# Routing by separate affinity products in four groups, expert weights fetched by ScalarE's queue, and four outer products made among the expert slots

**Profile.** The page is one execution under the profiler, slowest core; times in us unless marked ns, Lnnn a source line. Parts: engine busy times, 40 slices in busy tenths (PEclk is TensorE's granted clock), DMA queues, the critical chain, the costliest instruction groups (busy, mean ns, idle before and its releaser), DMA issues.

```text
span 266.2 us, 5187 instructions
## 1 busy us (share of the span) xinstructions
PE 215.6 (81%) x1245; PEld 159.1 (60%) x1245; DVE 199.5 (75%) x453; ACT 98.5 (37%) x281; POOL 146.1 (55%) x148
## 2 busy tenths in 40 slices
PE   5978898600088999999898977599999999999992
PEld 5734456500078999998887876255565565565552
DVE  5968945968426889975554645399999999999894
ACT  1376787438236445554343432011111211112110
POOL 3005377777101445444443346978888788888740
PEclk9999999955559999999999999999999999999996
DMA  7791011124525675646565660190010000010011
GB/s 208 204 304 72 23 50 50 54 91 120 164 65 141 185 177 180 182 144 176 166 175 143 167 176 24 51 262 25 20 30 23 21 29 20 22 30 21 20 30 42
DMA packets 29820, 27.18 MB, mean 102 GB/s; under 512 B 3736, under 2 KB 22611, under 8 KB 29792
## 3 DMA queue, kind: packets, MB, share of 16 engines
q1 hardware_dynamic: 26848, 22.37, 30.9%
q0 software_dynamic: 2272, 4.25, 4.8%
q10 hardware_dynamic: 672, 0.23, 0.4%
HBM read 19.96 MB, written 7.34 MB: 103 GB/s over the span
## 4 chain that ended last, share of the span: by engine, by line
PE 51%; DVE 24%; POOL 8%; issue 8%; DMA 6%; ACT 1%; SPq 1%; DVEq 0%; POOLq 0%
PE bank L594 14%; PE bank L557 12%; PE bank L603 11%; DVE m L853 6%; DVE attn L860 6%; POOL expert_rows L283 5%; PE bank L494 4%; PE bank L554 3%; DMA w1s<-in_L_ffn_w 2%; DVE row L701 2%; DVE st L669 2%; PE bank L586 2%; PE bank L545 2%; DMA xin<-in_L_attn_x 2%; DMA expert_rows<-row,pos_i 1%
## 5 line engine op out<-in xcount | busy, mean ns | idle before, releaser
L303 POOL DMA_INDIRECT token_gates<-gate,rows x39 | 38.3, 983 | 61.5 <-ACT gate L458 57.9
L293 POOL TENSOR_TENSOR kv<-proj 128x1024 f32<-128x1024 f32 x32 | 62.4, 1951 | 15.0 <-PE bank L557 14.4
L557 PE MATMUL bank<-kv,tri 128*128 128x512 f32 x128 | 63.1, 595 | 4.2 <-POOL kv L293 4.2
L283 POOL DMA_INDIRECT expert_rows<-row,pos_i x32 | 32.0, 1000 | 32.8 <-issue 32.5
L594 PE MATMUL bank<-xlT,w1s 128*128 128x128 f32 x312 | 45.2, 290 | 5.5 <-issue 4.4
L853 DVE TENSOR_TENSOR m<-bank,proj 128x1024 f32<-128x1024 f32 x32 | 39.1, 1221 | 10.3 <-PE bank L557 10.2
L594 PEld LDWEIGHTS bank<-xlT,w1s 128*128 128x128 f32 x312 | 39.5, 198 | 10.0 <-issue 8.2
L874 DVE TENSOR_TENSOR hT<-bank,nb_sb 128x512 f32<-128x512 f32 x39 | 27.0, 692 | 24.6 <-PE bank L594 24.0
L603 PE MATMUL bank<-w_sb,hT 128*128 x312 | 42.1, 279 | 0.2 <-DVE hT L874 0.2
L603 PEld LDWEIGHTS bank<-w_sb,hT 128*128 128x128 f32 x312 | 38.7, 195 | 0.5 <-issue 0.4
L860 DVE TENSOR_REDUCE attn<-m 128x128 f32<-128x1024 f32 x32 | 38.8, 1211 | 0.3
(11 more groups left out here) (134 smaller groups left out, 285.6 us busy)
## 6 DMA issues: line engine op xcount, KB each, us to landing
w1s<-in_L_ffn_w SPq DMA_DIRECT2D x39, 256.0 KB, 2.8
rows<-expert_rows SPq DMA_DIRECT2D x39, 65.5 KB, 2.3
xin<-in_L_attn_x SPq DMA_DIRECT2D x4, 512.0 KB, 6.5
row<-token_gates SPq DMA_DIRECT2D x8, 256.0 KB, 5.3
out_dram<-xin SPq DMA_DIRECT2D x32, 64.0 KB, 1.5
token_gates<-gate,rows POOLq DMA_INDIRECT x39, 3.0
expert_rows<-pad_rows SPq DMA_DIRECT2D x8, 65.5 KB, 2.2
b_all<-in_L_ffn_b SPq DMA_DIRECT2D x1, 512.0 KB, 10.5
```

The costliest lines, as they stand in the source:

```text
L283: g.indirect_dma_start(table[:, :], bass.IndirectOffsetOnAxis(ap=pos_i[:, n:n + 1], axis=0), row[:, n, :], None).then_inc(scat_in, 16)
L293: g.tensor_tensor(kv[:, n % 2, :].rearrange("p (h e d) -> p h e d", d=DH, h=H), k3.unsqueeze(2).to_broadcast([P, H, DH, DH]), v3.unsqueeze ...
L303: g.indirect_dma_start(gates[:, :], bass.IndirectOffsetOnAxis(ap=rows[:, s % RL, RID:RID + 1].bitcast(I32), axis=0), gate[:, s % RG, :], N ...
L557: return t.matmul(prefix[:, n % 2, half * BANK:(half + 1) * BANK], tri[:, :], kv[:, n % 2, half * BANK:(half + 1) * BANK], start=True, sto ...
```

**Old kernel.**

| engine | busy us | share of the span |
|---|---|---|
| TensorE, matmul | 215.6 | 81% |
| VectorE | 199.5 | 75% |
| ScalarE | 98.5 | 37% |
| GpSimd | 146.1 | 55% |

**Computes.**

```python
xn = _layernorm(x)                                   # x: 8 sequences x 512 tokens x 128
# linear attention, 16 heads of 8, no softmax
q, k = _l2norm(heads(xn @ Wq)), _l2norm(heads(xn @ Wk))
v, beta = heads(xn @ Wv), _sigmoid(xn @ Wb + bb)
scores = einsum('blhd,bthd->bhlt', q, k) * beta[..., None] * tril
s = einsum('bhlt,bthe->blhe', scores, v).reshape(B, L, 128) @ Wo
# one of 8 experts for each token
aff = xn @ centroids.T
eid = argmax(aff)
alpha = _sigmoid(sum(xn * centroids[eid]))
xln = _layernorm(xn) * ln_g[eid] + ln_b[eid]
ffn = relu(xln @ w1[eid] + b1[eid]) @ w2[eid] + b2[eid]     # 128 -> 512 -> 128
g = _silu(xn + alpha * ffn)
out = x + s * g
```

**Change tried.** The affinities leave the projection and become small products of their own, one for each tile, which follow the transposes of a group; the projections of that group come behind them, and the routing works on affinities in PSUM. Norms and routing use the same four groups (4, 8, 12, 8 tiles), and x is loaded by these groups. The links of VectorE's dependent small operations are filled with statistics or normalisations of later tiles. SyncE fetches the first four w1, and ScalarE's queue the others. TensorE waits for all scatters and makes 24 dummy products before the first slot. The outer products have four buffers, and GpSimd makes the first four behind the gates of slots 24, 27, 30 and 33. The products with Wo lag behind attention by up to six tiles at first.

```diff
-PW = CA + E
+PW = CB + H
+KB = 4
+OUTERS_FROM = 24
+RANKS_BEHIND = (1, 2, 3, 2)
+AB = 6
+OUTPUTS_TILL = [0, 0, 0, 0, 0, 0, 2, 4] + list(range(6, NT - 1))
-NORM_GROUPS = (slice(0, 2 * TPS), slice(2 * TPS, 4 * TPS), slice(4 * TPS, NT))
-PLACE_GROUPS = (slice(0, TPS), slice(TPS, 3 * TPS), slice(3 * TPS, 6 * TPS), slice(6 * TPS, NT))
+GROUPS = (slice(0, TPS), slice(TPS, 3 * TPS), slice(3 * TPS, 6 * TPS), slice(6 * TPS, NT))
...
@@ SyncE
-            for s in range(2 * WR):
-                load_rows(s)
-            for s in range(WR, SLOTS):
-                load_w1(s)
-                if s + WR < SLOTS:
-                    load_rows(s + WR)
+            for s in range(SLOTS):
+                load_rows(s, first_rows[s] if s < 4 else row_of(s))
...
@@ GpSimd
             for s in range(SLOTS):
                 write(s)
-                if s >= SLOTS - 2:
-                    outer_product(s - (SLOTS - 2))
+                if s >= OUTERS_FROM and s % 3 == 0 and (s - OUTERS_FROM) // 3 < KB:
+                    outer_product((s - OUTERS_FROM) // 3)
...
@@ ScalarE
+            for i, n in enumerate(GROUPS):
+                for k in range(n.start, n.stop):
+                    out_xT(k)
+                if i + 1 < len(GROUPS):
+                    rough_scales(i + 1)
+                for k in range(n.start, n.stop):
+                    out_proj(k)
+                    if k == n.start + 1:
+                        gates_of_tokens(i)
...
+            def load_w1(s, e):
+                act.wait_ge(hT_ps_ok, s - WR + 1)
+                act.dma_start(w1s[s % WR][:, :], w1[bass.ds(e, 1), :, :].rearrange("o d f -> d (o f)")).then_inc(w1_in[s % WR], 16)
...
                     e = expert_of(s + 3)
+                    if s + 3 >= WR:
+                        load_w1(s + 3, e)
...
@@ TensorE
+            for i, group in enumerate(GROUPS):
+                turn_xn(group.start)
+                turn_xn(group.start + 1)
+                for n in range(group.start, group.stop):
+                    if n + 2 < group.stop:
+                        turn_xn(n + 2)
+                    affinities(i, n)
+                if i == 0:
+                    pe.wait_ge(w_in, 64)
+                for n in range(group.start, group.stop):
+                    project(n)
+                    if n - group.start == RANKS_BEHIND[i]:
+                        ranks(i)
...
-                if n >= 2:
-                    output_product(n - 2)
+                for k in range(OUTPUTS_TILL[n], OUTPUTS_TILL[n + 1]):
+                    output_product(k)
...
+            pe.wait_ge(bias_ok, 1)
+            e = expert_of(0)
+            pe.wait_ge(pos_ok, len(GROUPS))
+            pe.wait_ge(scat_in, 16 * NT)
+            stay_awake(24)
             transpose_x(0)
             transpose_x(1)
-            pe.wait_ge(bias_ok, 1)
-            pe.wait_ge(pos_ok, len(PLACE_GROUPS))
-            e = expert_of(0)
...
+            product(SLOTS - 1, e)
+            attention(0)
+            pe.wait_ge(z_ok, SLOTS)
+            for n in range(1, NT):
                 attention(n)
...
@@ VectorE
+            statistics_till(ends[0])
+            variances(0, nothing)
+            scales(0, lambda: statistics(ends[1]))
+            normalise_till(ends[0])
+            second_scale(0, lambda: statistics(ends[1]))
+            statistics_till(ends[1])
+            variances(1, lambda: statistics(ends[2]))
+            experts_of_tokens(0, lambda: statistics(ends[2]))
+            scales(1, lambda: statistics(ends[2]))
...
             logits(0)
+            experts_of_tokens(len(GROUPS) - 1, nothing)
+            places_of_tokens(len(GROUPS) - 1, nothing)
+            dve.wait_ge(pos_ok, len(GROUPS))
+            slot_tables()
             logits(1)
+            for b in range(SEQS_HALF):
+                squared_norms(b)
+            clamped_norms(0)
...
             for n in range(NT):
                 attention(n)
-                if n >= 2:
-                    gated_sums(n - 2)
+                for k in range(OUTPUTS_TILL[n], OUTPUTS_TILL[n + 1]):
+                    gated_sums(k)
```

More of the change, by code:

```diff
@@ L106, in build @@
         sh1 = sb("sh1", [P, NT])
-        xT = sb("xT", [D, TPS, P])
-        kv = sb("kv", [P, 2, KVW])
+        xT = sb("xT", [D, NT, P])
+        kv = sb("kv", [P, KB, KVW])
         m = sb("m", [P, KVW])
@@ L119, in build @@
         eq = sb("eq", [P, PLACED, E])
-        oh = sb("oh", [P, E, NT], BF16)
-        taken = sb("taken", [P, E, NT], BF16)
-        first_tile = sb("first_tile", [P, E, NT], BF16)
+        counts = [n.stop - n.start for n in GROUPS]
+        oh = [sb(f"oh{i}", [P, E, 1 + c], BF16) for i, c in enumerate(counts)]
+        taken = [sb(f"taken{i}", [P, E, 1 + c], BF16) for i, c in enumerate(counts)]
+        first_tile = [sb(f"first_tile{i}", [P, E, 1 + c], BF16) for i, c in enumerate(counts)]
         pos = sb("pos", [P, NT])
@@ L158, in build @@
         s_ps = bank[:, 7, 0:D]
-        ranks_ps = bank[:, 7, 0:E * PLACED]
-        total_ps = bank[:, 7, E * PLACED:E * PLACED + E]
+        aff_ps = [bank[:, 6 + i % 2, 0:E * c].rearrange("p (n e) -> p n e", e=E) for i, c in enumerate(counts)]
+        ranks_ps = [bank[:, 6 + i % 2, E * PLACED:E * (PLACED + c)] for i, c in enumerate(counts)]
+        total_ps = bank[:, 7, 2 * E * PLACED:2 * E * PLACED + E]
         bias_ps = bank[:, 0:2, :].rearrange("p i c -> p (i c)")
@@ L180, in build @@
          u_ok, o_ok, last_ok, out_in) = S.values()
-        x_in = [sem(f"x_in{i}") for i in range(SEQS // 2)]
+        x_in = [sem(f"x_in{i}") for i in range(len(GROUPS))]
         w1_in = [sem(f"w1_in{i}") for i in range(WR)]
@@ L203, in _ @@
         def _(sp):
-            for i in range(SEQS // 2):
-                two = slice(i * 2 * TPS, (i + 1) * 2 * TPS)
-                sp.dma_start(xin[:, two, :], xt[:, two, :]).then_inc(x_in[i], 16)
+            for i, n in enumerate(GROUPS):
+                sp.dma_start(xin[:, n, :], xt[:, n, :]).then_inc(x_in[i], 16)
             sp.dma_start(bb_bc[:, :], bb.partition_broadcast(P)).then_inc(bb_in, 16)
@@ L227, in _ @@
             sp.wait_ge(iota_ok, 2)
+            for s in range(WR):
+                e = sp.value_load(sexp_i[0:1, s:s + 1], min_val=0, max_val=E - 1)
+                sp.dma_start(w1s[s % WR][:, :], w1[bass.ds(e, 1), :, :].rearrange("o d f -> d (o f)")).then_inc(w1_in[s % WR], 16)
             for e in range(E):
@@ L230, in _ @@
                 sp.dma_start(table[bass.ds(r, P), :], pad_rows[:, :]).then_inc(pad_in, 16)
-            for s in range(WR):
-                load_w1(s)
+            first_rows = [row_of(s) for s in range(4)]
             sp.wait_ge(pad_in, 16 * E)
             sp.wait_ge(scat_in, 16 * NT)
-            for s in range(2 * WR):
-                load_rows(s)
-            for s in range(WR, SLOTS):
-                load_w1(s)
-                if s + WR < SLOTS:
-                    load_rows(s + WR)
+            for s in range(SLOTS):
+                load_rows(s, first_rows[s] if s < 4 else row_of(s))
             for r in range(RG):
@@ L274, in scatter @@
             def scatter(n):
-                for i, group in enumerate(PLACE_GROUPS):
+                for i, group in enumerate(GROUPS):
                     if n == group.start:
@@ L279, in scatter @@
                         pool.wait_ge(xn_ok, group.stop)
-                for i, group in enumerate(NORM_GROUPS):
-                    if n == group.start:
                         pool.wait_ge(ln_ok, i + 1)
@@ L313, in add_input @@
                 g.tensor_tensor(xin[:, n, :], row[:, n, RN:RN + D], xin[:, n, :], ALU.add).then_inc(o_ok, 1)
-            for n in range(2, NT):
+            for n in range(KB, NT):
                 outer_product(n)
-                if n >= 5:
-                    add_input(n - 5)
-            for n in range(NT - 5, NT - LAST):
+                if n >= KB + 5:
+                    add_input(n - KB - 5)
+            for n in range(NT - KB - 5, NT - LAST):
                 add_input(n)
@@ L383, in out_xT, with out_proj @@
                 act.wait_ge(xT_ps_ok, n + 1)
[L384 to L391, removed]
+                a.copy(xT[:, n, :], bank[:, 4 + n % 2, 0:P]).then_inc(xT_ok, 1)
+            def out_proj(n):
                 act.wait_ge(pj_ps_ok, n + 1)
                 a.copy(proj[:, n:n + 1, :], bank[:, n % 4:n % 4 + 1, 0:PW]).then_inc(pj_ok, 1)
[L394 to L403, removed]
+            rough_scales(0)
+            for i, n in enumerate(GROUPS):
+                for k in range(n.start, n.stop):
[6 more added lines that the diff above has]
+                        gates_of_tokens(i)
             act.wait_ge(pj_ok, NT)
[L405 to L408, removed]
+            for b in range(SEQS_HALF):
                 squares(b)
             gates_of_keys(0)
-            rough_norms(0)
             for b in range(SEQS_HALF, SEQS):
                 squares(b)
+            rough_norms(0)
             gates_of_keys(1)
```

(162 more changed lines are left out.)

77 lines of the change are left out of this document (22 added, 55 removed).

**Predicted.** Four stages were to decide: routing until the last scattered row lands, 39 expert slots bound by TensorE, a gap, and attention with VectorE and TensorE nearly full. Sum: 265.0 - 4.5 (routing) - 4.5 (slots) - 11 (gap) = 245 us, range 238 to 252.

**After the run.** Slower: a run takes 4.7% more time than it did.

The changed kernel took 276.79, 278.32, 279.98 and 282.57 us, median 279.15 us, against 265.26 us for the kernel before on the same chip: ratio 1.0469, 95% interval 1.0408 to 1.0529. It became 4.7% slower; the slowest of the four runs was a disturbed one and is left out of the ratio. The execution that was profiled is the fastest of the four, 276.79 us with a span of 274.8 us, and the profiled one of the kernel before took 268.08 us, 2.8 us more than its median. The two traces thus differ by 8.7 us, the medians by 13.9 us.

What follows compares the result with a forecast made beforehand.

Steps and rivals of the forecast that it cites:

- Attention itself keeps its pace.: In attention, with VectorE and TensorE both nearly full: the pace was to stay as before, with no term in the sum.
- The later slots near the early pace: -4.5 us.: In the expert slots: with w1 on ScalarE's queue, the later 23 were to near 2.0 us a slot, -4.5 us.
- the strongest way to lose: In the slots: 35 issues of 0.45 us and as much again on ScalarE, +31 us, time 281 us; slower had chance 0.03.
- The gap: -11 us.: Between last expert product and attention: four outer products made during the slots let attention start at once, -11 us.
- Routing: -4.5 us.: In routing: the second group's scatters begin some 4.5 us earlier, the 28 behind keep their price, -4.5 us.
- Slot start: zero.: Before the first slot: 24 more dummy products lose some 4 us, which slots starting at full clock give back; zero.

**Why the prediction was wrong.**

The forecast was 245 us (238 to 252), 20 us faster; the kernel took 279.15 us, 14 us slower than the 265.26 us before. The main cause is two orders of work inside the change, each worth about 10 us. With the products with Wo, which make attention's output, put back to one a tile, two tiles behind attention, the changed kernel took 269.06 us. With the issue of w1 on ScalarE moved behind the scaling of the next slot's rows it took 269.84 us. With both it took 259.12 us, ratio 0.9751 to the kernel before.

**"Attention itself keeps its pace."** This step failed most. Holding the outputs back until the gates land meant making them up two at a time in tiles 5, 6 and 7. They share one PSUM buffer, so the second waits until VectorE has multiplied the first with its gate, and VectorE does that only at the end of its tile. TensorE stood still for 2.6 us in mid-tile, and then VectorE waited for TensorE: engines that overlap elsewhere took turns. The three tiles took 18.1 us, against 8.4 us in the kernel before and 8.4 us with one output a tile put back. From VectorE's first tile to the end it was 96.0 us before, 104.5 us after and 94.7 us with one output a tile. The code showed both the two outputs a tile and the single buffer; the prediction looked only at when the gates would land.

**"The later slots near the early pace: -4.5 us."** The prediction counted on w1, the first weights of each slot's expert, no longer waiting behind row loads in SyncE's queue, and in its sum it put ScalarE's part, the issue, at nothing. ScalarE works in the order of its program. For each slot it scales rows (xl), TensorE transposes them, and ScalarE turns the transpose into xlT: a ring of two engines. The issue came between xlT and the next xl. There ScalarE was idle for 0.69 us, against 0.17 us without the issue: about 0.5 us more in a ring that had little to spare. A slot took 2.33 us on average from 85 to 145 us, against 2.00 in the earlier slots of the kernel before. That one part alone, put into the kernel before, gave 272.07 us, ratio 1.0207. With the same issue behind the next xl the slots ran at 2.00 and 2.11 us and took 82.8 us, against 89.6 us before. ScalarE was idle for more than half of the time in the slots, which was no protection.

The gain that the step counted on was there, but smaller. In two runs of the changed kernel that differ only in who issues w1, the slots took 85.5 us with w1 from SyncE's and 82.8 us with w1 from ScalarE's behind xl: 2.7 us, not 4.5. The rest of the 6.8 us from 89.6 to 82.8 was not the queue's; two traces with and without the 24 dummy products put 2.3 us of it down to these.

The prediction named ScalarE as the strongest way to lose, at 281 us, and gave slower 3 in 100. That the time came near 281 us is chance: the issue on ScalarE cost about 9 us by its place, not 31, and the rest was a loss in attention that this case did not have.

The Trainium skill, "PSUM — Partial Sum Buffer", section "Engine vs sequencer instructions", says that ScalarE's queue is strictly first in, first out; the trace agrees, since the gate behind the issue started 0.69 us after xlT, at 128.19 us, though the z that it reads had been ready since 126.0 us at the latest. The skill's "Trainium Kernel Development and Optimization", section "Key Constraints", says that issuing DMAs from several engines concurrently only saves the sequencer's issue time; here SyncE was spared 35 issues and ScalarE took them over, and whether the 2.7 us that this gave at best are issue time alone no run shows.

**"The gap: -11 us."** Mis-sized by misreading the chain of waits, the work that ended last, followed back from the end. The last expert piece in it ended at 160.04 us, where the chain passed to GpSimd; the last expert product ended at 164.98 us. And 171.37 us was the second attention tile, while the first began at 168.11 us. TensorE's gap was 3.1 us, not 11.3. The mechanism was right: after the change attention follows the last product at once, and from there to VectorE's first tile is 1.9 instead of 5.3 us, -3.4 us.

**"Routing: -4.5 us."** The second group's scatters did begin 4.5 us earlier, at 26.85 instead of 31.33 us, but the last one only 2.6 us earlier: the scatters behind it did not keep their price, as GpSimd now idled 2.2 us before the third group, at 38.94 us, where it had gone on without a gap before. And the first row load was issued at 70.61 us against 70.89 us before, because another wait ended last, and the first transpose came at 75.02 us against 73.34 us. The timeline of SyncE's queue after, with the dummy products (L477), the scaling of the second slot's rows and the first two transposes:

```profile
55.24 3.64 SPq L237 DMA_DIRECT2D w1s<-in_L_ffn_w  x4
59.65 8.51 SPq L240 DMA_DIRECT2D expert_rows<-pad_rows  x8
70.61 10.71 SPq L231 DMA_DIRECT2D rows<-expert_rows  x12
...
67.74 7.44 PE L477 MATMUL bank<-ident 128*128 128x128 f32 x48 [7.80 <-DMA expert_rows<-row,pos_i]
...
73.08 0.40 ACT L425 ACTIVATE xl<-rows 128x128 f32<-128x128 f32 x1 [0.20 <-DMA rows<-expert_rows]
...
75.02 0.38 PE L589 MATMUL bank<-ident,xl 128*128 128x128 f32 x2
```

and SyncE's queue before:

```profile
54.95 8.09 SPq L230 DMA_DIRECT2D expert_rows<-pad_rows  x8
63.80 4.16 SPq L218 DMA_DIRECT2D w1s<-in_L_ffn_w  x4
70.89 7.95 SPq L224 DMA_DIRECT2D rows<-expert_rows  x8
```

The change puts the first four w1 ahead of the padding rows, and the row loads wait for the padding. The padding thus goes out from 59.65 instead of 54.95 us, and its issue ends at 68.16 us, after the last scatter has landed (67.61 us). The rows were even so scaled by 73.48 us, and in this execution the dummy products, which start once the last scatter has landed, held the first transposes for another 1.5 us. This is read from the order in the traces; no run put the padding first, so its worth is open.

**"Slot start: zero."** The dummy products were to lose time before the first slot and give it back by a full clock. Both parts are in the traces: 1.5 us lost as above, and, with both repairs in, slots of 83.0 us with the dummies and 85.3 us without. In time the zero held as far as the runs can tell: without them the ratio was 0.9795 (0.966 to 0.9931), with them 0.9751.

Put together on the traces: +0.6 us to the first slot, +2.9 in the slots, -3.4 in the gap, +8.5 in attention, +8.6 us in all; the rest of the 14 us between the medians lies in which executions were profiled (2.8 us above the median before, 2.4 us below it after).

**What to carry to other kernels.**

Before work is moved onto an idle engine, follow the ring in which that engine takes part and see where in its order the new instruction stands: between xlT and the next xl, 35 issues of w1 cost 9 us more than behind it. When output is held back to be made up later, ask how many buffers it passes through and which engine frees them; two in one tile through one buffer make two overlapping engines take turns. And read the end of a stage from the engine's own timeline, since the chain of waits may leave the engine before its stage ends.

**What the runs showed that was not expected.**

- A DMA issue on ScalarE's queue shows 0.34 us in the trace, but ScalarE was idle for 0.69 us around it, between the end of xlT and the gate; with the issue moved away that idle time was 0.17 us.
- The granted clock fell among the waits of attention. TensorE stood still for 2.56 us before the product at 186.20 us and again before that at 191.60 us; the window of the kernel after around the second wait (busy PE, weight load, VectorE, ScalarE, GpSimd, then the granted clock) reads:

```profile
190.00:196.00 6.00, 4.37 (x13) 2.69 (x13) 1.90 (x5) 0.53 (x2) 1.17 (x3) 0.72 0.04 12
```

  Part of this stretch ran at the lower of the two levels, 1.2 GHz; the product with Wo at 191.60 us shows 0.76 us where the others show 0.46. With one output a tile, and without these waits, the clock was 1.00 from 186 to 196 us.
- The routing of one program varied. In the profiled executions of the changed kernel and of its five variants with the same routing code, the last scatter began between 63.50 and 67.85 us. In the stretch from 18 to 45 us the granted clock was 1.00 in the kernel before, 0.94 in the changed kernel and 0.75 in the changed kernel with both repairs:

```profile
18.00:45.00 27.00, 26.03 (x100) 17.00 (x100) 16.37 (x92) 15.00 (x47) 13.12 (x14) 0.75 0.23 72
```

  Whether the clock is why these executions were later was not tested.
